# A two-block Perceiver forward pass: the state-space mixer in token halves, late score scaling, and the probabilities' low parts one attention step later

## The chip, the cores and the metric

One core of one Trainium2 chip runs the whole program in one launch. The metric is the device time of that launch in microseconds (us). All inputs start in HBM and the result goes back there.

## What is computed

`x` is 8 sequences of 64 tokens with 512 features, 512 rows in all; `ctx` is 8 x 256 x 128. Six residual layers follow each other, each on a layernormed `x`:

```python
x = x + _L0_xattn_ref(_layernorm(x), ctx_512, Wq, Wkv_expand, Wout)   # 16 heads of 32, causal
x = x + _L0_attn_ref(_layernorm(x), qkv, o_proj, gamma, beta)         # one head of 512, across the 8 sequences' rows
x = x + _L0_ffn_ref(_layernorm(x), w_fc, w_proj)                      # ternary weights, quantised activations
x = x + _L1_xattn_ref(_layernorm(x), ctx_512, Wq, w_kc_q, ...)        # 16 heads, latent K and V with rotation
x = x + _L1_attn_ref(_layernorm(x), delta, alpha, beta, gamma)        # state-space mixer, below
x = x + _L1_ffn_ref(_layernorm(x), Wg, Wu, Wd, Wr, Ag, ..., Bd)       # gated MLP, 8 low-rank experts, top 2

def _L1_attn_ref(x, delta, alpha, beta, gamma):                       # x is (8, 64, 512): time is the first axis
    p = sigmoid(delta) * sigmoid(alpha); q = 1.0 - p
    vander = exp(arange(L) * log(q))
    k = einsum('dnl,dn->dl', p * beta * vander, gamma * scale)
    x_f = rfft(transpose(x, (1, 2, 0)), n=2 * L); k_f = rfft(k, n=2 * L)
    return silu(transpose(irfft(x_f * k_f, n=2 * L)[..., :L], (2, 0, 1)))
```

In the mixer L is 8 and the product of spectra is a causal convolution, so an output row is a sum over eight lags, each lag being a shift by 64 of the 512 rows and a factor per feature.

## The kernel before

**Tiles.** `X` holds the residual stream in SBUF as four token tiles of 128 rows (index t). Each layer normalises the tiles on VectorE (`x_stats`, `scales`, whose reciprocal square root is a chain of eleven or twelve small instructions, then `normalise`, L1369), transposes them on TensorE (`to_features`, L471) and writes them as features x tokens into `XT`. Products with fp32 precision are made from two reduced-precision parts, high and low: ScalarE casts a PSUM bank to the high part (`high`, L1013), VectorE subtracts it from the bank to make the low part (`low`, L1316), and TensorE multiplies three times (`three`, L460 to L462). Bank, high and low are thus a chain of three engines behind nearly every stage. Large weights are split into the two parts in SBUF, the high one by ScalarE, the low one by POOL in pieces of 512 columns (L1816).

**What sets the order.** There is no scheduler: each engine's program is written by hand, and the eight PSUM banks are handed out in the order of `psum_plan`. A bank is taken again only when its last reader has signalled (`begin`, `bank_free`), so a late reader holds up whatever product comes eight turns later. POOL and VectorE wait on each other by semaphores that count.

**Start (first cross attention).** SP loads `x`, the context, the constants and then `wq` (1 MB). TensorE makes context keys and values (K, V: L476, L485), transposes the normalised x (T0), makes queries (q), then for four groups of heads scores S (L508), transposed probabilities PT (L520), outputs O (L532), with folded weights Wqk (L542) put in between. `softmax0_shift` adds the mask with a fixed factor `HD0 ** -0.5`; `softmax0_divide` divides by the sums (L1416, L1418).

**Second cross attention.** 32 steps, one for each of 4 head groups g and 8 batches s, in a software pipeline written out by `attention_step`: step n issues the scores of step n (`sc`), transposes the probabilities of step n - 2 (`ptr`, L786), some folded weights (`wo2`, `w3`, `qr`, `qp`), output products `y3` of the group before, and context products `cc` (L460 with PTW,KVN) for pairs of batches. In step n VectorE takes the maximum of the scores (L1659), makes the low part of ptr(n - 2) (L1316 on PTW) and the reciprocal of the sums (L1667), then the step's other low parts. ScalarE takes the exponentials (L1226), POOL scales the probabilities by the reciprocal (L1877), TensorE transposes them.

```python
                    elif x[0] == "ptr":
                        b = x[2]
                        low(ptw[b % 4][:, 1, :, :].rearrange("p k n -> p (k n)"), x, ptw_high, n - 1,
                            ptw[b % 4][:, 0, :, :].rearrange("p k n -> p (k n)"))
                        if n < NB * G1:
                            dve.wait_ge(*emptied(("sc", n // NB, n % NB)))
                            dve.reciprocal(mxs[:, u + 4:u + 6], mxs[:, u + 2:u + 4]).then_inc(recip_made, 1)
```

**Mixer.** Four more steps (STEPS = 36) drain the pipeline. VectorE and POOL build the lag tiles (a diagonal 128 x 128 matrix per lag and feature chunk c: LAGH, LAGL; L1651, L1886). When all four token tiles have got their y3 (L1374), they are normalised (`NXM`), transposed (T4) and split. `lagged(c)` makes 8 lags x 3 products over up to 512 columns for feature chunk c, ScalarE applies Silu to a bank (L1265), TY transposes back, and VectorE adds a feature chunk of all tokens to X (L1702) and takes its statistics. After chunk 3 the next norm is computed for all tokens (`NX`), then T5, the router (`lt`, `lg`), the experts' inputs (`ug`, `uu`), a chain of small VectorE instructions for the two best experts' masks (L1719 to L1742), and the MLP, 11 chunks f of 128 hidden features (`base`, `expert`, `expert_down`, `down`). POOL splits AGU and all MLP chunks (RING) into low parts.

## Time and profile before

| | |
|---|---|
| three timed runs | 598.81, 600.25 (median), 602.45 us |
| the profiled execution | own time 597.97 us, span 595.8 us |
| granted TensorE clock, mean over the span | 0.983 |
| TensorE busy, with matmuls | 542.0 us (91%), 2802 matmuls |
| VectorE busy | 354.5 us (59%) |
| ScalarE busy | 270.0 us (45%) |
| POOL busy | 156.9 us (26%) |
| chain that ended last | TensorE 60%, VectorE 21%, ScalarE 11%, issue 4%, POOL 3%, DMA 1% |

Engines: PE is TensorE, DVE is VectorE, ACT is ScalarE, POOL is GpSimd, SP issues the DMAs. "Busy" counts neither waiting nor branches. In a timeline row, "[1.42 <-DVE PTW L1316]" is the time for which the engine stood idle just before that row and the instruction that released it; "x4" is the number of like instructions put together in the row. The mean of 0.983 is made of stretches at the higher of the clock's two levels (2.4 GHz, shown as 1.00) and a few at half of it.

### The profile page before, as it was taken

What the parts mean: (1) busy time and instruction counts of PE and PEld (TensorE: products, weight loads), DVE (VectorE), ACT (ScalarE), POOL (GpSimd) and SP (SyncE); (2) the same over time, 40 slices, a digit from 0 to 9 for tenths busy, and PEclk for the clock granted to TensorE, in tenths of its full rate; (3) what the DMA queues carried; (4) which work ended last, traced back from release to release, by engine and by line L of the source; (5) the groups of instructions that cost most, each with busy time, mean ns of one, the idle gap of its engine ahead of it and who ended that gap; (6) DMA issues with size and microseconds to landing.
All of it is one profiled execution on the core that took longest, in us unless ns stands there. A gap on an engine that the chain in (4) does not pass through costs nothing.

```text
span 595.8 us, 7531 instructions
## 1 busy us (share of the span) xinstructions
PE 542.0 (91%) x2802; PEld 430.5 (72%) x2802; DVE 354.5 (59%) x725; ACT 270.0 (45%) x500; POOL 156.9 (26%) x182
## 2 busy tenths in 40 slices
PE   6789999989999998999999898859498999989997
PEld 3556666767788867888888786749476777767775
DVE  5486379878889975654654665871736434444410
ACT  4855303178964346543544535223216545563300
POOL 5500200220754051221121133306020242784000
PEclk9999999999999999999999999968799999999999
DMA  9430133070060305104200203001003322110000
GB/s 348 171 141 2 52 161 141 1 281 3 0 274 2 151 0 191 49 1 150 89 2 1 88 1 110 25 0 50 0 1 156 150 102 98 48 50 1 1 36 36
DMA packets 7380, 47.08 MB, mean 79 GB/s; under 512 B 816, under 2 KB 1072, under 8 KB 4272
## 3 DMA queue, kind: packets, MB, share of 16 engines
q1 hardware_dynamic: 7344, 46.59, 20.7%
q8 instruction: 23, 0.38, 0.3%
q14 instruction: 13, 0.11, 0.0%
HBM read 45.54 MB, written 1.05 MB: 78 GB/s over the span
## 4 chain that ended last, share of the span: by engine, by line
PE 60%; DVE 21%; ACT 11%; issue 4%; POOL 3%; DMA 1%; SPq 0%; DVEq 0%; ACTq 0%
PE bank L460 12%; PE bank L462 11%; PE bank L461 11%; PE bank L542 4%; DVE STG L1756 2%; PE bank L970 2%; PE bank L968 2%; PE bank L969 2%; PE bank L471 2%; PE bank L786 2%; PE bank L710 1%; PE bank L689 1%; PE bank L749 1%; POOL STG L1845 1%; PE bank L532 1%
## 5 line engine op out<-in xcount | busy, mean ns | idle before, releaser
L1877 POOL TENSOR_SCALAR PW<-PW,CONST 128x256 f32<-128x256 f32 x64 | 30.0, 482 | 122.8 <-DVE CONST L1667 112.7
L1816 POOL TENSOR_TENSOR RING<-STG,RING 128x512 fp32r<-128x512 f32 (+1 forms) x33 | 39.5, 1227 | 77.3 <-ACT RING L1253 77.3
L1316 DVE TENSOR_TENSOR PTW<-bank,PTW 128x512 fp32r<-128x512 f32 x32 | 22.1, 690 | 47.0 <-ACT PTW L1013 47.0
L1756 DVE TENSOR_TENSOR STG<-STG,bank 128x512 f32<-128x512 f32 x33 | 22.5, 683 | 36.2 <-ACT STG L1281 36.0
L1226 ACT ACTIVATE PW<-bank,CONST 128x256 f32<-128x256 f32 x32 | 15.2, 475 | 56.1 <-DVE CONST L1659 56.0
L460 PE MATMUL bank<-XT,RING 128*128 128x512 f32 x88 | 35.3, 402 | 4.8 <-POOL RING L1816 2.9
L1845 POOL TENSOR_SCALAR STG<-STG,CONST 128x512 f32<-128x512 f32 x24 | 19.2, 819 | 76.3 <-DVE CONST L1486 76.3
L461 PE MATMUL bank<-XT,RING 128*128 128x512 f32 x88 | 34.3, 390 | 0.0
L462 PE MATMUL bank<-XT,RING 128*128 128x512 f32 x88 | 34.3, 390 | 0.0
L661 PE MATMUL bank<-FCT,XT 128*128 128x512 f32 x128 | 30.6, 393 | 1.9 <-DVE XT L1316 1.9
L460 PE MATMUL bank<-WO,CC 128*128 128x512 f32 x64 | 27.1, 423 | 4.8 <-DVE CC L1316 2.5
L689 PE MATMUL bank<-PJT,HT 128*128 128x512 f32 x128 | 30.4, 394 | 0.9 <-ACT HB L1137 0.7
L661 PEld LDWEIGHTS bank<-FCT,XT 128*128 128x128 f32 x128 | 23.7, 188 | 7.0 <-DVE XT L1316 2.3
L542 PE MATMUL bank<-STG 128*128 128x512 f32 x64 | 28.5, 592 | 0.0
L689 PEld LDWEIGHTS bank<-PJT,HT 128*128 128x128 f32 x128 | 23.7, 188 | 6.5 <-ACT HB L1137 1.1
L1763 DVE TENSOR_TENSOR HS<-STG,HS 128x512 fp32r<-128x512 f32 x22 | 17.4, 790 | 16.6 <-ACT HS L1286 16.6
L1281 ACT ACTIVATE STG<-bank 128x512 f32<-128x512 f32 x33 | 19.6, 594 | 16.1 <-PE bank L462 13.7
L461 PE MATMUL bank<-WO,CC 128*128 128x512 f32 x64 | 25.7, 401 | 0.0
L462 PE MATMUL bank<-WO,CC 128*128 128x512 f32 x64 | 25.6, 400 | 0.0
L1013 ACT CAST XT<-bank 128x512 fp32r<-128x512 f32 x24 | 13.2, 592 | 27.4 <-PE bank L471 27.3
L460 PEld LDWEIGHTS bank<-XT,RING 128*128 128x128 f32 x88 | 16.5, 188 | 11.7 <-DVE STG L1756 6.0
L1286 ACT CAST HS<-STG 128x512 fp32r<-128x512 f32 x22 | 13.7, 621 | 21.6 <-DVE STG L1756 21.6
(305 smaller groups left out, 1563.6 us busy)
## 6 DMA issues: line engine op xcount, KB each, us to landing
STG<-in_queries SPq DMA_DIRECT2D x4, 2176.0 KB, 8.5
STG<-in_mlp SPq DMA_DIRECT2D x11, 704.0 KB, 4.1
STG<-in_values SPq DMA_DIRECT2D x4, 1280.0 KB, 6.8
STG<-in_fc SPq DMA_DIRECT2D x4, 1024.0 KB, 5.8
STG<-in_pj SPq DMA_DIRECT2D x4, 1024.0 KB, 5.0
STG<-in_fold_qk SPq DMA_DIRECT2D x1, 2048.0 KB, 11.7
STG<-in_fold_vo SPq DMA_DIRECT2D x1, 2048.0 KB, 7.6
WDF<-in_wd SPq DMA_DIRECT2D x2, 1024.0 KB, 6.9
```

What stands on the lines that cost most here:

```text
L460: pe.matmul(o, w[0], m[0], start=start, stop=False)
L461: pe.matmul(o, w[0], m[1], start=False, stop=False)
L462: return pe.matmul(o, w[1], m[0], start=False, stop=stop)
L542: last = pe.matmul(o[:, :], raw[:, 512 * k + P * n:512 * k + P * (n + 1)], raw[:, 2048 + 512 * k:2048 + 512 * (k + 1)], start=(k == 0), st ...
L661: last = pe.matmul(o[:, :], xt[:, s, k, P * t:P * (t + 1)], fct[:, k, 512 * n:512 * (n + 1)], start=(k == 0 and s == 0), stop=(k == KC - 1 ...
L689: last = pe.matmul(o[:, :], ht[:, t % 2, s, f, :], pjt[:, f, :], start=(f == 0 and s == 0), stop=(f == F0 // P - 1 and s == 1))
L1281: act.activation(sg[k % 2], psum(x)[:, :], ACT.Silu).then_inc(silu_made, 1)
L1316: dve.tensor_tensor(dst, psum(x)[:, :] if src is None else src, high.bitcast(F32), ALU.subtract).then_inc(*freed(x))
L1756: dve.tensor_tensor(hh[k % 2], sg[k % 2], bank[bank_of[x] + 1][:, :], ALU.mult).then_inc(*freed(x))
L1816: last = pool.tensor_tensor(dst[:, s], raw[:, s], high[:, s].bitcast(F32), ALU.subtract)
L1845: last = pool.tensor_scalar(stg4[:, i, s], stg4[:, i, s], wtot[:, at + 3:at + 4], MAGIC, ALU.mult, ALU.add)
L1877: last = pool.tensor_scalar(pw[:, b % 4, i, :], pw[:, b % 4, i, :], mxs[:, u + 4 + i:u + 5 + i], 1.0, ALU.mult, ALU.mult)
```

## The change

Line numbers of the changed kernel differ: its low part is L1409 and its reciprocal L1768.

**Start.** ScalarE centres x by its mean (Identity with a bias); VectorE makes only the means ahead of it, and the reciprocal deviation is computed later and multiplied into the score scale, one factor per token, in four instructions of 256 columns a group instead of two of 512. The transposes T0 come before V(1) to V(3); ScalarE splits T0 before the key and value blocks. `softmax0_divide(0)` comes before `softmax0_shift(1)`, the exponentials and copies are reordered, and Wqk folds are split in two around O(2) and around O(3) and TO.

**Second layer and first MLP.** `v(0)` and the weight mean `wf` stand before the scores `s1`, half of v(2) ahead of pt1, half behind; T2(0) before y1(2), y1(3); T2(1) and T2(2) in the middle of an up-projection; the rounding of the weights and the signs are moved accordingly.

**Second cross attention.** VectorE works on step n - 1 where it worked on step n. The last drain steps are cut (STEPS = 34), wo2 and y3 of the last group are issued earlier, and all eight lag tiles are built in steps 24 to 27, four on VectorE and four on POOL.

```diff
+            def probs_low(n):
+
+                if n >= 2:
+                    x = ("ptr", (n - 2) // NB, (n - 2) % NB)
+                    dst = ptw[(n - 2) % 4]
+                    low(dst[:, 1, :, :].rearrange("p k n -> p (k n)"), x, ptw_high, n - 1,
+                        dst[:, 0, :, :].rearrange("p k n -> p (k n)"))
+                if n < NB * G1:
+                    u = 16 * (n % 4)
+                    dve.wait_ge(*emptied(("sc", n // NB, n % NB)))
+                    dve.reciprocal(mxs[:, u + 4:u + 6], mxs[:, u + 2:u + 4]).then_inc(recip_made, 1)
 
             for n in range(STEPS):
...
+                if n > 0:
+                    probs_low(n - 1)
...
+                step = n - NB * (G1 - 1)
+                if 0 <= step < KC:
+                    lag_matrices(step % 2, 1 + step // 2 * 2)
+            probs_low(STEPS - 1)
...
-                        low(ptw[b % 4][:, 1, :, :].rearrange("p k n -> p (k n)"), x, ptw_high, n - 1,
-                            ptw[b % 4][:, 0, :, :].rearrange("p k n -> p (k n)"))
-                        if n < NB * G1:
-                            dve.wait_ge(*emptied(("sc", n // NB, n % NB)))
-                            dve.reciprocal(mxs[:, u + 4:u + 6], mxs[:, u + 2:u + 4]).then_inc(recip_made, 1)
```

**Mixer.** Products, Silu, transposes and norms go by halves of 256 tokens. `near` is lags 0 to 3, `far` lags 4 to 7; the first half needs only its own tokens:

```diff
+            output(G1 - 1, 2)
+            contexts(G1 - 1, 3)
+            tokens2(0)
+            tokens2(1)
+            output(G1 - 1, 3)
...
+            for c in range(KC):
+                lag_products(0, c, near, True, True)
+            tokens2(2)
+            tokens2(3)
+            lag_products(1, 0, far, True, False)
+            lag_products(1, 1, far, True, False)
+            mixed(0)
+            mixed(1)
+            lag_products(1, 2, far, True, False)
+            lag_products(1, 3, far, True, False)
...
+            lag_products(1, 0, near, False, True)
+            lag_products(1, 1, near, False, True)
+            lag_products(1, 2, near, False, True)
+            tokens3(0)
+            tokens3(1)
+            lag_products(1, 3, near, False, True)
...
+            base(0, 0, early)
+            mixed(2)
+            mixed(3)
+            base(0, 1, early)
+            base(1, 0, early)
+            base(1, 1, early)
+            tokens3(2)
+            tokens3(3)
+            router_logits(0)
...
+            router_logits(1)
```

All columns times lags are the same as before; the 96 lag matmuls become 144 shorter ones, three per lag and piece. The low parts of MLP chunks 0 and 1 and of AGU move from POOL to VectorE (one instruction each). Three one-element activations load the tables for Silu (behind the split of T4(1)), Exp (behind the copy of the router's logits) and Silu again (behind the router's exponential). ScalarE copies ug and uu to SBUF, and VectorE reads the masks from PSUM.

VectorE, steps 22 and 23 of the second cross attention. A TENSOR_REDUCE is a step's maximum, PTW a low part of transposed probabilities (the bank tells whose: bank6 in the last PTW row of the first piece is ptr(21), bank0 is ptr(20)), RECIPROCAL that of a step's sums. Before:

```order
L1659 TENSOR_REDUCE CONST<-bank7 128x2
L1316 TENSOR_TENSOR PTW0<-bank0,PTW0 128x512
L1667 RECIPROCAL CONST<-CONST 128x2
L1316 TENSOR_TENSOR QP0<-bank1,QP0 128x8x64
L1316 TENSOR_TENSOR QP0<-bank2,QP0 128x8x64
L1316 TENSOR_TENSOR WO2<-bank3,WO2 128x512
L1316 TENSOR_TENSOR CC<-bank4,CC 128x2x4x64
L1659 TENSOR_REDUCE CONST<-bank5 128x2
L1316 TENSOR_TENSOR PTW0<-bank6,PTW0 128x512
L1667 RECIPROCAL CONST<-CONST 128x2
```

Now:

```order
L1775 TENSOR_REDUCE CONST<-bank7 128x2
L1409 TENSOR_TENSOR PTW1<-bank3,PTW1 128x512
L1768 RECIPROCAL CONST<-CONST 128x2
L1409 TENSOR_TENSOR QP0<-bank1,QP0 128x8x64
L1409 TENSOR_TENSOR QP0<-bank2,QP0 128x8x64
L1409 TENSOR_TENSOR WO2<-bank3,WO2 128x512
L1409 TENSOR_TENSOR CC<-bank4,CC 128x2x4x64
L1775 TENSOR_REDUCE CONST<-bank5 128x2
L1409 TENSOR_TENSOR PTW0<-bank0,PTW0 128x512
L1768 RECIPROCAL CONST<-CONST 128x2
```

The places are the same; behind the maximum of step 23 (bank5) now stands the low part of ptr(20) (bank0) and the reciprocal of step 22, which before stood behind the maximum of step 22.

VectorE at the end of that stage, from the last steps on. Before:

```order
L1316 TENSOR_TENSOR PTW<-bank,PTW 128x512
L1316 TENSOR_TENSOR CC<-bank,CC 128x2x4x64
L1651 TENSOR_TENSOR LAGL<-CONST,LAG 128x1024
L1374 TENSOR_TENSOR X<-X,bank 128x512
L1343 BN_STATS CONST<-X 128x6
L1344 BN_AGGR CONST<-CONST 128x2
L1316 TENSOR_TENSOR PTW<-bank,PTW 128x512
L1651 TENSOR_TENSOR LAGL<-CONST,LAG 128x1024
L1374 TENSOR_TENSOR X<-X,bank 128x512
```

Now:

```order
L1462 TENSOR_SCALAR NXM<-X,CONST 128x512 x2
L1409 TENSOR_TENSOR CC<-bank,CC 128x2x4x64
L1409 TENSOR_TENSOR XT<-bank,XT 128x4x128 x2
L1467 TENSOR_TENSOR X<-X,bank 128x512
L1436 BN_STATS CONST<-X 128x6
L1437 BN_AGGR CONST<-CONST 128x2
```

No lag tile is left there, and the first two token tiles are normalised and split before X gets its last additions (the next nine rows left out are another chain of `scales`).

ScalarE in the mixer. Before:

```order
L1013 CAST XT<-bank 128x4x128 x4
L1247 CAST AGU<-STG 128x1056
L1253 CAST RING<-STG 128x1408 x2
L1265 ACT_TABLE_LOAD
L1265 ACTIVATE YM<-bank 128x512 x4
L1013 CAST XT<-bank 128x4x128 x4
L1253 CAST RING<-STG 128x1408
```

Now:

```order
L1080 CAST XT<-bank 128x4x128 x2
L1333 ACT_TABLE_LOAD
L1333 ACTIVATE small<-CONST 128x1
L1336 CAST AGU<-STG 128x1056
L1342 CAST RING<-STG 128x1408 x2
L1327 ACTIVATE YM<-bank 128x2x256 x2
L1080 CAST XT<-bank 128x4x128 x2
L1327 ACTIVATE YM<-bank 128x2x256 x2
L1080 CAST XT<-bank 128x4x128 x2
```

The table is loaded ahead of the casts, and each half's Silu stands between the splits of the token tiles.

## Rows read from the trace of the kernel before

**Rows 1.** Windows by stage: busy time of each engine, granted clock, DMA share, GB/s

```profile
0.00:70.50 70.50, 57.04 (x289) 36.92 (x289) 42.91 (x66) 40.39 (x78) 20.21 (x25) 1.00 0.36 140
226.00:362.00 136.00, 132.40 (x836) 113.33 (x837) 75.73 (x142) 68.11 (x192) 29.50 (x58) 1.00 0.17 63
362.00:402.40 40.40, 28.32 (x151) 23.49 (x149) 30.15 (x66) 13.64 (x32) 8.00 (x12) 0.87 0.13 50
402.40:440.70 38.30, 30.50 (x169) 25.92 (x170) 14.61 (x51) 11.95 (x16) 13.15 (x12) 0.87 0.06 20
440.70:461.90 21.20, 18.56 (x87) 14.22 (x85) 13.84 (x32) 9.87 (x17) 0.00 (x0) 1.00 0.28 114
```

**Rows 2.** Waits of PE: total us, times, longest us

```profile
PE bank L476 <- DMA KVRAW<-in_kv: 5.6, 1, 5.6
PE bank L520 <- DVE PR L1418: 2.2, 1, 2.2
PE bank L786 <- POOL PW L1877: 1.4, 2, 0.7
```

**Rows 3.** Timeline of the start (start us, us), and one DMA issue (us to landing)

```profile
3.76 0.43 SPq L397 DMA_DIRECT2D STG<-in_wq  x1
...
14.57 2.31 POOL L1816 TENSOR_TENSOR WQO<-STG,WQO 128x512 fp32r<-128x512 f32 x1 [6.89 <-DVE WQO L1384]
15.67 2.48 DVE L1316 TENSOR_TENSOR XT<-bank,XT 128x512 fp32r<-128x512 f32 x4
18.39 0.47 PE L460 MATMUL bank<-XT,WQO 128*128 128x512 f32 x1 [3.51 <-DVE XT L1316]
...
STG<-in_wq SPq DMA_DIRECT2D x1, 1024.0 KB, 7.5
```

**Rows 4.** Timeline of second cross attention, steps 22 and 23

```profile
334.85 0.68 DVE L1659 TENSOR_REDUCE CONST<-bank 128x2 f32<-128x512 f32 x1
337.10 0.69 DVE L1316 TENSOR_TENSOR PTW<-bank,PTW 128x512 fp32r<-128x512 f32 x1 [1.57 <-ACT PTW L1013]
337.96 0.94 POOL L1877 TENSOR_SCALAR PW<-PW,CONST 128x256 f32<-128x256 f32 x2 [3.77 <-DVE CONST L1667]
340.09 0.28 PE L786 MATMUL bank<-CONST,PW 128*128 128x128 f32 x1
340.16 0.68 DVE L1659 TENSOR_REDUCE CONST<-bank 128x2 f32<-128x512 f32 x1
```

**Rows 5.** Timeline of PE from the last group's start to the mixer

```profile
369.07 0.39 PE L460 MATMUL bank<-PTW,KVN 128*128 128x256 f32 x1 [1.42 <-DVE PTW L1316]
373.56 0.47 PE L460 MATMUL bank<-WO,CC 128*128 128x512 f32 x1 [2.34 <-DVE WO L1316]
397.06 3.65 PE L471 MATMUL bank<-CONST,NXM 128*128 128x128 f32 x16 [4.48 <-DVE NXM L1369]
```

**Rows 6.** Timeline of lag tiles on POOL and DVE

```profile
377.72 3.76 POOL L1886 TENSOR_TENSOR LAGL<-CONST,LAG 128x1024 fp32r<-128x1024 f32 x2
379.69 2.86 DVE L1651 TENSOR_TENSOR LAGL<-CONST,LAG 128x1024 fp32r<-128x1024 f32 x1
384.59 1.22 DVE L1651 TENSOR_TENSOR LAGL<-CONST,LAG 128x1024 fp32r<-128x1024 f32 x1
```

**Rows 7.** Timeline of the mixer and the router: PE, then ACT

```profile
407.27 0.24 PE L460 MATMUL bank<-XT,LAGH 128*128 128x64 f32 x1
407.57 0.48 PE L460 MATMUL bank<-XT,LAGH 128*128 128x512 f32 x1
...
426.78 3.37 PE L471 MATMUL bank<-CONST,NX 128*128 128x128 f32 x16 [5.95 <-DVE NX L1369]
431.80 0.39 PE L460 MATMUL bank<-XT,AGU 128*8 128x512 f32 x1 [1.65 <-DVE XT L1316]
...
438.10 1.28 ACT L1272 ACT_TABLE_LOAD   x1
439.40 0.23 ACT L1272 ACTIVATE CONST<-CONST 128x32 f32<-128x32 f32 x1
```

More of the change, by code:

```diff
@@ L604, in _, with values1, output1 @@
                 filled(("t", m), last)
+            for n in range(KC):
+                pe.wait_ge(*emptied(("Wvo", n)))
+            def values1(t, k0=0, k1=KC):
+                if k0 == 0:
+                    begin(("v", t))
+                for k in range(k0, k1):
+                    last = three(psum(("v", t))[:, :], [xt[:, s, k, P * t:P * (t + 1)] for s in (0, 1)],
+                                 [wvo[:, s, k, :] for s in (0, 1)], k == 0, k == KC - 1)
+                if k1 == KC:
+                    filled(("v", t), last)
+            def output1(t):
+                pe.wait_ge(*emptied(("v", t)))
+                o = begin(("y1", t))
+                filled(("y1", t), pe.matmul(o[:, :], PT1[:, P * t:P * (t + 1)], vf[:, t, :], start=True, stop=True))
+            values1(0)
+            pe.wait_ge(fc_summed, 4)
+            o = begin(("wf",))
+            filled(("wf",), pe.matmul(o[:, 0:4], ones, parts[:, 0:4], start=True, stop=True))
             for m in range(KC):
@@ L612, in _ @@
             filled(("s1",), last)
[L613 to L631 removed]
             values1(1)
+            values1(2, 0, 2)
             pe.wait_ge(p1_exp, 1)
@@ new lines, in _, with router_logits @@
+            lag_products(1, 1, near, False, True)
[3 more added lines that the diff above has]
+            lag_products(1, 3, near, False, True)
+            def router_logits(h):
+                o = begin(("lt",)) if h == 0 else psum(("lt",))
+                n = slice(HALF * h, HALF * (h + 1))
+                for k in range(KC):
+                    last = three(o[0:E1, n], [agu[:, s, 1024 + E1 * k:1024 + E1 * (k + 1)] for s in (0, 1)],
+                                 [xt[:, s, k, n] for s in (0, 1)], h == 0 and k == 0, k == KC - 1, shared=True)
+                if h == 1:
+                    filled(("lt",), last)
@@ L920, in base @@
                     at = 512 * part + P * k
-                    last = three(o[:, :], [ring[:, f % 3, s, at:at + P] for s in (0, 1)],
-                                 [xt[:, s, k, :] for s in (0, 1)], k == 0, k == KC - 1)
-                if part == 1:
+                    last = three(o[:, n], [ring[:, (f + 1) % 3, s, at:at + P] for s in (0, 1)],
+                                 [xt[:, s, k, n] for s in (0, 1)], n.start == 0 and k == 0, k == KC - 1, shared=True)
+                if part == 1 and n.stop == 2 * HALF:
                     filled(("gu", f, 0), last)
@@ L976, in _ @@
             mask_transposed(1)
-            base(1, 0)
+            base(1, 1, late)
             mask_transposed(2)
@@ L1707, in _ @@
[L1707 to L1712 removed]
+                if n < NB * G1:
+                    x = ("sc", n // NB, n % NB)
+                    dve.wait_ge(*full(x))
+                    dve.tensor_reduce(mxs[:, u:u + 2], psum(x)[:, :].rearrange("p (i k) -> p i k", i=2),
+                                      AX_X, ALU.max, negate=True).then_inc(max_made, 1)
@@ L1713, in _ @@
+            for t in (0, 1):
+                low_tile("T5", t, xt_high, 5 * T + t + 1)
+            mixed_added(2)
+            mixed_added(3)
+            scales(5, 2, 4, 1e-5)
+            normalise(nx, 2, 4)
+            for t in (2, 3):
                 low_tile("T5", t, xt_high, 5 * T + t + 1)
```

501 lines of the change are left out of this document (267 added, 234 removed).

## The prediction

> **What bounds the kernel now.** I read the windows by stage first [rows 1]. TensorE is busy nearly throughout the attention steps (132.40 of 136.00 us, only 3.60 idle) but not at the start (57.04 of 70.50), in the drain between the attention and the first lag product (28.32 of 40.40), in the mixer and router (30.50 of 38.30), nor in the first MLP chunks (18.56 of 21.20). In the last three stages together 22.5 us are idle, and in two of them the granted clock's mean is 0.87 where in the others it is 1.00. So TensorE sets the time, and what can be had is its idle time at three places and the time at half clock beside it. Then the waits of PE [rows 2] and the timelines [rows 3, 4, 5, 7] tell who ends each gap: mostly VectorE, behind a chain bank, cast, low part, or statistics, reciprocal root, normalise. Over the whole run PE waits only 1.4 us for the probabilities that POOL scales [rows 2]: the attention steps have no gap for the late split to fill.
>
> **Start.** Of 13.46 idle us the first 5.6 are the context's landing [rows 2], which stays; 3.51 end with T0's low parts [rows 3], 2.2 with the first softmax's division [rows 2]; some 2.1 are smaller. The change takes the reciprocal root out of the way of the first tiles. What is late next is `wq`: issued at 3.76, 7.5 us to landing, so there at 11.2 [rows 3]; its cast, its low part and T0's low parts stand in a row on VectorE. A two-input instruction of 1024 columns took 1.22 [rows 6], which I take for each of the two first; with the low parts' 2.48 [rows 3] that is 4.9, and POOL's part of wq beside it, of which one piece took 2.31 [rows 3], is about as long. It gives 16.1 where the first query product now starts at 18.39 [rows 3]: 2.2 gained. Dividing group 0 ahead of shifting group 1 takes about as much as a shift away from the 2.2 wait, and the smaller gaps shrink by 1 to 1.5: **-5.3** in all. Twice as many scale-and-mask instructions of half the size cost only their overhead, beside TensorE. Bounds: -8 (all but the landing) and -3 (the first product's gain, little more).
>
> **Second layer, first MLP.** Halves of v(2), T2 inside the up-projections and reordered signs fill gaps that are each under 1.2 us, while VectorE's own chain (out, tokens, scales, statistics) is as long as before. I take **0**, with -2.7 as the far bound.
>
> **Attention steps.** Before, the reciprocal of step 22 follows its own maximum (334.85), the wait of 1.57 for ScalarE's cast, and the low part at 337.10; POOL scales from 337.96 to 338.90, and ptr(22) starts at 340.09 [rows 4]: 1.19 us in hand. Now the reciprocal of step 22 stands behind the maximum of step 23, which starts at 340.16 and ends at 340.84. With the same 0.86 from low part to POOL and 0.94 on POOL the probabilities are ready at 342.6, 3.7 later than before and 2.5 after ptr(22) starts now. In full steps the next maximum comes while TensorE still has several microseconds of folds and products ahead of ptr, so nothing is lost; in the light ones (around each change of group, where no folds are left) the 2.5 us show, since ptr's bank, the cc products of its pair and whatever takes that bank eight turns later all wait. In exchange VectorE no longer stands 1.57 us for the cast in every step, 47 us over 30 steps, but that idle time has no price where TensorE is busy 97% of the stage. Three such passages before step 24 (groups 0, 1, 2) at 2.5: **+7.5**. Bounds: 0 (the maximum comes earlier by VectorE's saved wait and covers it) and +10.
>
> **Step 24 to the first lag product.** 12.1 us of idle time [rows 1], of which 1.42, 2.34 and 4.48 have rows [rows 5]. The lag tiles are built earlier, y3 of the first two tiles is normalised under the other two's products, and only two of four T4 transposes (half of 3.65 us [rows 5], 1.8) stand before the first product. I let all of the 12.1 go, 1.8 more for the transposes and 1.6 for products no longer at half clock (26% of 40.4 us, 10.5, most of it idle; I take 3.2 of products): 15.5. New waits: in steps 24 to 27 both engines build a lag tile in each step. Beside POOL's (3.76 for two) VectorE's took 2.86 us, alone 1.22 [rows 6], 1.64 more. I let one in two or three meet where VectorE is on the path, 1.3; the drain's last ptr again late, 1.0; the norm of the first two tiles and cc(3,3)'s low part ahead of T4's, 1.5. Together 3.8: **-11.7**. Bounds: -15.5 and -6.
> The Trainium skill, page "GPSIMD Engine Reference", section "1. Specifications", says that GpSimd shares its SBUF interfaces with VectorE, and that VectorE instructions with two SBUF inputs contend; the pair of 2.86 and 1.22 agrees with it [rows 6]. By that rule every lag tile of VectorE would meet one of POOL's.
>
> **First lag product to the end of the first chunk (461.9).** Idle are 7.80 and 2.64 us [rows 1]; 5.95 of these are the wait for the last norm, 1.65 that for T5's low parts [rows 7]. The halves put base products of the first 256 tokens and the second half's lag products there. A mean clock of 0.87 over 38.3 us means 26% or 10.0 us at half clock; about 3.8 of them lay in the wait of 5.95, so products ran 6.2 us at half, and 3.1 go. Removed: 13.5. Added: the two T4 transposes, 1.8; 48 more matmuls, three of 64 columns taking 0.30 us from 407.27 to 407.57 [rows 7], less what two halves of one matmul share, 1.4; and three new waits, the Silu of the first half before its transposes (2.6, a bank, two casts of T4 on ScalarE between), T5 of the second half (1.1), and the first expert product behind two masked copies (2.1). Together 9.0: **-4.5**. Bounds: -8 and +2.
> The table loads for Silu and Exp go ahead of their first users. Before, the Exp load of 1.28 us stood between the logits' copy and the exponential, which followed at once at 439.40 [rows 7]; the mask chain becomes shorter by it, inside what is counted above.
> The Trainium skill, "ScalarE: Activation LUTs", section "What ACT_TABLE_LOAD costs", gives about 1283 ns for the load and some 1380 ns of drain, 2.66 us a switch. The load's 1.28 agrees, and the next activation at once does not show the drain [rows 7]; by the page the mask chain would gain 1.3 us more.
>
> **MLP.** Slots shift and POOL has two chunks less; nothing there waited for it in the first chunks. 0.
>
> **Sum.** -5.3 + 0 + 7.5 - 11.7 - 4.5 = -14.0. Against the profiled execution's own 597.97 this is 584.0. That execution is 2.3 us below the median of the runs shown, so against 600.25 it is **586.2**.
>
> **Rivals.**
> A. *The late split is free.* The wait of 1.57 that VectorE loses brings every maximum forward, and ptr(n) is never late. For it: 47 us of VectorE idle time vanish, and full steps have room. Against it: 1.19 us in hand against a shift of 3.7 in the light step [rows 4]. It gives 586.2 - 7.5 = 578.7. Chance 0.17.
> B. *The lag tiles meet in all four steps* on VectorE's path: 4 x 1.64 = 6.6 instead of 1.3 [rows 6], 591. Chance 0.10. It is the page's rule on shared interfaces at its full reach.
> C. *TensorE falls to half clock in the mixer*, because many short waits take the place of few long ones. In two stages of the trace the mean was 0.87 with idle time in them [rows 1]; if half of the mixer's 30 us of products ran at half, up to 13 us come on top: 599. Chance 0.07.
> D. *Slower: the late reciprocal is on the path in every step.* If POOL's scaled probabilities decide each ptr, the loss is per step and not per group. Everything else gains 21.5; from (21.5 + 3) / 30 = 0.82 us a step the kernel is slower by over 0.5%, and at 1.0 it takes 600.25 - 21.5 + 30 = 608.8. For it: the shift of 3.7 us is as long as the light step; against it: in full steps, most of the 30, folds cover it. Chance 0.05.
> E. *The change does not do what it says at the start and in the mixer:* `wq` and the last norm's chain stay last and the new waits eat half of both gains, 5 less: 591 to 592. Chance 0.08.
>
> **How the numbers follow.** The forecast has 0.53. A measurement of this kernel tells about 0.5% (3 us) from no change. Faster: forecast, A, B and E, 0.88, and a little of C: 0.89. Within 0.5%: most of C and a corner of D: 0.06. Slower: 0.05. The range: down to A with a little more at the start, 575; up to B and E with the bounds of the mixer's waits, 595; D and most of C lie outside.
>
> **What would show it.** Right: the first query product at about 16; ptr(22) some 2.5 us later against the maximum of step 22, with PE gaps ended by POOL PW in the light steps (now 1.4 us in all, then about 7); between step 24 and the first lag product under 5 us of idle time; no gap over 3 us in the mixer; Silu and Exp table loads with nothing waiting for them. Wrong: PE idle before L786 as little as before (A); VectorE lag tiles of 2.8 us four times (B); a mean clock under 0.97 (C); a wait for POOL PW in every step (D).

## The result and the profile after

The changed kernel took 593.76 us (median of four runs, 592.70 to 594.98); the kernel before took 600.71 in the same comparison (four runs). The ratio is 0.9886, 95% interval 0.9848 to 0.9923: faster by 6.95 us. The forecast was 586.2, 14.0 us faster; the time lies in the range, but the gain is just under half of the forecast one. The profiled execution of the changed kernel took 593.26 us with a span of 591.1, against 597.97 and 595.8 before: 4.7 less. The profiles show less than the 6.95 because the kernel before was profiled in one of its best executions: in the executions on record its mean clock runs from 0.983 (598.1 us) to 0.972 (602.7 us).

I cut both executions at the same five events: the first product of y0, the first maximum of the second cross attention, ptr(24), the first lag product, and the first expert product of the fourth chunk. The forecast's stages end at 362.0 and 461.9 of the kernel before instead; each of its terms falls into the stage of the same name. Windows of the changed kernel between them, which answer to [rows 1]; columns as there, the mean granted clock stands before DMA share and GB/s:

```profile
0.00:65.20 65.20, 55.99 (x288) 36.41 (x289) 42.79 (x74) 43.17 (x83) 22.27 (x25) 1.00 0.38 151
222.50:353.10 130.60, 121.70 (x760) 103.41 (x758) 69.66 (x131) 62.96 (x175) 23.37 (x51) 0.99 0.18 65
353.10:398.90 45.80, 39.71 (x211) 32.02 (x212) 30.20 (x61) 17.30 (x45) 14.83 (x18) 0.93 0.12 44
398.90:475.40 76.50, 69.85 (x448) 62.17 (x447) 46.05 (x114) 31.54 (x49) 10.02 (x9) 0.96 0.19 70
```

And the kernel before, cut at the same events:

```profile
227.20:349.30 122.10, 119.00 (x760) 102.09 (x759) 67.32 (x128) 62.09 (x175) 23.47 (x50) 1.00 0.19 70
349.30:402.40 53.10, 40.70 (x221) 33.68 (x219) 38.01 (x80) 18.50 (x48) 14.04 (x19) 0.90 0.10 38
402.40:480.10 77.70, 67.12 (x331) 54.78 (x332) 35.16 (x92) 30.76 (x45) 19.68 (x18) 0.93 0.18 68
```

| stage | before | after | difference | forecast |
|---|---|---|---|---|
| start, to y0 | 70.5 | 65.2 | -5.3 | -5.3 |
| second layer, first MLP | 156.7 | 157.3 | +0.6 | 0 |
| attention, to ptr(24) | 122.1 | 130.6 | +8.5 | +7.5 |
| drain, to the first lag product | 53.1 | 45.8 | -7.3 | -11.7 |
| mixer and first MLP chunks | 77.7 | 76.5 | -1.2 | -4.5 |
| rest | 115.7 | 115.7 | 0 | 0 |

The start and the rest came as forecast and the attention nearly so. The drain gives 4.4 less and the mixer 3.3 less. The waits of PE that answer to [rows 2] (total, times, longest):

```profile
PE bank L469 <- DVE PTW L1409: 6.6, 6, 1.7
PE bank L808 <- POOL PW L2004: 4.2, 4, 1.8
PE bank L980 <- DVE STG L1884: 2.6, 1, 2.6
PE bank L534 <- DVE PR L1517: 1.8, 1, 1.8
```

Waits for the low parts PTW and the scaled probabilities PW were 1.4 and 1.4 us and are 6.6 and 4.2. The start, answering to [rows 3]: VectorE has wq at 11.13, its two instructions and T0's low parts end at 16.01, and the first query product follows.

```profile
11.13 1.23 DVE L1477 CAST WQO<-STG 128x2048 fp32r<-128x2048 f32 x1 [1.46 <-DMA STG<-in_wq]
12.39 1.23 DVE L1479 TENSOR_TENSOR WQO<-STG,WQO 128x1024 fp32r<-128x1024 f32 x1
13.53 2.48 DVE L1409 TENSOR_TENSOR XT<-bank,XT 128x512 fp32r<-128x512 f32 x4
...
16.26 0.47 PE L469 MATMUL bank<-XT,WQO 128*128 128x512 f32 x1
```

Steps 22 and 23, answering to [rows 4]: the maximum of step 23, the low part of ptr(20), the reciprocal of step 22, POOL's scaling, and ptr(22), for which PE now waits 1.82 us.

```profile
340.90 0.68 DVE L1775 TENSOR_REDUCE CONST<-bank 128x2 f32<-128x512 f32 x1
341.49 0.68 DVE L1409 TENSOR_TENSOR PTW<-bank,PTW 128x512 fp32r<-128x512 f32 x1
342.09 0.16 DVE L1768 RECIPROCAL CONST<-CONST 128x2 f32<-128x2 f32 x1
342.34 0.93 POOL L2004 TENSOR_SCALAR PW<-PW,CONST 128x256 f32<-128x256 f32 x2 [4.63 <-DVE CONST L1768]
343.33 0.44 PE L808 MATMUL bank<-CONST,PW 128*128 128x128 f32 x2 [1.82 <-POOL PW L2004]
```

The late low part shows in other rows: scores (QR,KR) that wait for a bank until VectorE has read it for PTW, and in the drain context products that wait for the part itself and a product (KVT,QP) that waits for a bank again.

```profile
285.77 0.59 PE L469 MATMUL bank<-QR,KR 64*128 64x512 f32 x2 [1.53 <-DVE PTW L1409]
331.41 0.59 PE L469 MATMUL bank<-QR,KR 64*128 64x512 f32 x2 [1.53 <-DVE PTW L1409]
...
366.96 0.39 PE L469 MATMUL bank<-PTW,KVN 128*128 128x256 f32 x1 [0.96 <-DVE PTW L1409]
372.47 0.38 PE L469 MATMUL bank<-KVT,QP 128*128 128x256 f32 x1 [1.66 <-DVE PTW L1409]
```

Two pairs of lag tiles, answering to [rows 6], overlap: 2.86 on POOL at 352.98 beside VectorE's of 352.85, and 2.53 on VectorE at 363.18 beside POOL's of 362.73. In both the one that started second is the long one.

```profile
352.98 2.86 POOL L2012 TENSOR_TENSOR LAGH<-CONST,LAG 128x1024 fp32r<-128x1024 f32 x1
362.73 1.90 POOL L2012 TENSOR_TENSOR LAGH<-CONST,LAG 128x1024 fp32r<-128x1024 f32 x1
...
349.51 1.22 DVE L1749 TENSOR_TENSOR LAGH<-CONST,LAG 128x1024 fp32r<-128x1024 f32 x1
352.85 1.24 DVE L1749 TENSOR_TENSOR LAGL<-CONST,LAG 128x1024 fp32r<-128x1024 f32 x1
363.18 2.53 DVE L1749 TENSOR_TENSOR LAGL<-CONST,LAG 128x1024 fp32r<-128x1024 f32 x1
```

The mixer, answering to [rows 7]: the waits of 5.95 and 1.65 are gone, in their place stand one of 2.69 before the first early base product, one of 0.96 before the transposes T5 of the second half and one of 2.57 before the second expert product.

```profile
420.92 0.35 PE L469 MATMUL bank<-XT,RING 128*128 128x256 f32 x1 [2.69 <-DVE XT L1409]
...
452.15 0.62 PE L980 MATMUL bank<-UM,RING 128*128 128x512 f32 x1 [2.57 <-DVE STG L1884]
```

### The profile page after: what moved, and what is told of

Same layout as the page of the kernel before. It is cut to its first block, busy times and chain, and to the rows that moved or that the text cites. A ratio compares the mean times of both kernels' runs of the same rounds, so it can differ in the third digit from the quotient of the medians.

```text
span 591.1 us, 7760 instructions
## 1 busy us (share of the span) xinstructions
PE 546.1 (92%) x2910; PEld 436.7 (74%) x2910; DVE 360.4 (61%) x739; ACT 273.5 (46%) x508; POOL 150.3 (25%) x173
## 4 chain that ended last, share of the span: by engine, by line
PE 57%; DVE 26%; ACT 8%; issue 5%; POOL 2%; DMA 1%; SPq 0%; DVEq 0%; ACTq 0%; POOLq 0%
PE bank L469 11%; PE bank L471 10%; PE bank L470 10%; PE bank L558 3%; PE bank L683 2%; DVE STG L1884 2%; PE bank L1013 2%; PE bank L1012 2%; PE bank L1011 2%; PE bank L480 2%; DVE CONST L1568 2%; PE bank L732 2%; PE bank L771 2%; DVE CONST L1775 1%; PE bank L808 1%
## 5 line engine op out<-in xcount | busy, mean ns | idle before, releaser
L1943 POOL TENSOR_TENSOR RING<-STG,RING 128x512 fp32r<-128x512 f32 (+1 forms) x27 | 32.5, 1229 | 97.0 <-ACT RING L1342 54.0
L469 PE MATMUL bank<-XT,RING 128*128 128x512 f32 (+1 forms) x104 | 38.6, 372 | 7.1 <-POOL RING L1943 2.8
L471 PE MATMUL bank<-XT,RING 128*128 128x512 f32 (+1 forms) x104 | 37.5, 360 | 0.0
L470 PE MATMUL bank<-XT,RING 128*128 128x512 f32 (+1 forms) x104 | 37.4, 360 | 0.0
L1467 DVE TENSOR_TENSOR X<-X,bank 128x512 f32<-128x512 f32 x24 | 16.4, 684 | 28.7 <-PE bank L471 25.0
L469 PEld LDWEIGHTS bank<-XT,RING 128*128 128x128 f32 x104 | 20.0, 192 | 13.2 <-DVE STG L1884 5.2
L1080 ACT CAST CC<-bank 128x512 fp32r<-128x512 f32 x16 | 9.5, 592 | 33.5 <-PE bank L471 33.5
L1775 DVE TENSOR_REDUCE CONST<-bank 128x2 f32<-128x512 f32 x32 | 21.8, 684 | 4.4 <-PE bank L471 4.0
```

Source lines behind the costliest of these rows:

```text
L469: pe.matmul(o, w[0], m[0], start=start, stop=False, skip_group_check=shared)
L470: pe.matmul(o, w[0], m[1], start=False, stop=False, skip_group_check=shared)
L471: return pe.matmul(o, w[1], m[0], start=False, stop=stop, skip_group_check=shared)
L1775: dve.tensor_reduce(mxs[:, u:u + 2], psum(x)[:, :].rearrange("p (i k) -> p i k", i=2), AX_X, ALU.max, negate=True).then_inc(max_made, 1)
L1943: last = pool.tensor_tensor(dst[:, s], raw[:, s], high[:, s].bitcast(F32), ALU.subtract)
```

## The experiments

Every kernel was run in turn with the kernel before; the ratio to it is given with its interval, and times are medians. "The attention" and so on are the stages of the table, cut at the same events in each profile.

**1. The whole late split undone.** In the changed kernel, VectorE's order of the kernel before:

```diff
-                if n > 0:
-                    probs_low(n - 1)
+                probs_low(n)
...
-            probs_low(STEPS - 1)
```

> The changed kernel with one thing undone: in step n VectorE again makes the low part of ptr(n-2) and the reciprocal of step n, right behind the maximum of step n. Everything else of the change stays (start, mixer in halves, lag tiles in steps 24 to 27, cut drain). Theory L (the late low part and reciprocal are what ate the gain: waits for PTW 6.6 and for PW 4.2 us in the changed kernel's trace, and the half-clock stretches behind them): waits of PE for PTW low parts and PW fall under 4 us together, the attention up to ptr(24) takes 6 to 9 us less, and the time is 581 to 586. Rival M (the steps are longer for another reason, such as the lag tiles or the earlier wo2 and y3, and VectorE's order is worth nothing): 592 to 595, with the waits moved to other tiles.

590.13 us, ratio 0.9826 (0.9788 to 0.9863). The attention took 122.0 us, 8.6 less, as theory L said (6 to 9), but the drain 51.5 instead of 45.8, so that only 3.6 us are left and the time lies between the two ranges that I had given. Windows of the attention and the drain:

```profile
222.90:344.90 122.00, 118.75 (x759) 102.03 (x759) 68.69 (x128) 60.77 (x170) 25.33 (x51) 1.00 0.19 70
344.90:396.40 51.50, 42.02 (x212) 34.58 (x211) 33.26 (x64) 18.71 (x50) 14.08 (x17) 0.87 0.11 39
```

In the drain 9.5 us are idle, 4.1 of them in one wait for a context low part, and the mean clock is 0.87. VectorE in steps 24 to 26 shows why: the lag tiles stand in its program between a step's low parts and the next maximum, and beside POOL's they take up to 2.75 us; the wait of 1.56 for ScalarE's cast comes on top.

```profile
342.89 2.75 DVE L1749 TENSOR_TENSOR LAGH<-CONST,LAG 128x1024 fp32r<-128x1024 f32 x1
...
347.81 0.69 DVE L1409 TENSOR_TENSOR PTW<-bank,PTW 128x512 fp32r<-128x512 f32 x1 [1.56 <-ACT PTW L1080]
```

**2. The late split alone**, in the kernel before (low part of ptr(n-3) and reciprocal of step n-1 behind the maximum of step n, nothing else):

```diff
                         dve.tensor_reduce(mxs[:, u:u + 2], psum(x)[:, :].rearrange("p (i k) -> p i k", i=2),
                                           AX_X, ALU.max, negate=True).then_inc(max_made, 1)
+                        if n > 0:
+                            probs_low(n - 1)
+                            sums_inverted(n - 1)
...
```

> The kernel before with one thing done: VectorE's low part of ptr(n-3) and reciprocal of step n-1 behind the maximum of step n; start, lag tiles and mixer as before. Theory L: ptr(24) comes 8 to 9 us later than in the kernel before, with nothing gained later, so 607 to 612. Rival M: within 2 us of the kernel before, 599 to 602.

611.47 us, ratio 1.0182 (1.0151 to 1.0213), slower. The attention took 130.2 us instead of 122.1. Of the 10 us timed the profile gives 8 to this stage; its start is also 4.8 us longer, with two stretches at half clock (6.8 and 3.4 us) where no edit touches it, so the other 2 stay open. Done alone, the late split is a loss; it was carried by the other parts.

**3 and 4. The halves of the late split apart.** `sums_inverted` is the reciprocal taken out of `probs_low`. Third:

```diff
                 if n > 0:
                     probs_low(n - 1)
+                sums_inverted(n)
```

> The changed kernel, where VectorE makes the low part of ptr(n-3) behind the maximum of step n, as the change has it, but then the reciprocal of step n itself instead of that of step n-1. If the late reciprocal is the costly half (probabilities ready 3.7 us later), waits for PW vanish and the time is 585 to 589; if the late low part is (context products and banks wait for it), waits for PTW stay near 6.6 us and the time is 590 to 594.

588.35 us, ratio 0.9799 (0.9766 to 0.9832). The attention took 127.0 us and the drain 44.1. Fourth:

```diff
-                if n > 0:
-                    probs_low(n - 1)
+                probs_low(n)
+                if n > 0:
+                    sums_inverted(n - 1)
```

> The other half: low part of ptr(n-2) behind the maximum of step n, reciprocal one step late. If the late reciprocal is the costly half: 590 to 594, waits for PW at least 4 us. If the late low part is: 585 to 589, waits for PTW gone. The two halves' losses should add up to that between the changed kernel and the one with both undone, unless they hide each other.

606.44 us, ratio 1.0103 (1.0074 to 1.0132), slower. The attention took 143.7 us. The waits of PE in the fourth (total, times, longest), and in the third:

```profile
PE bank L808 <- POOL PW L2007: 22.7, 15, 3.9
```

```profile
PE bank L469 <- DVE PTW L1409: 6.2, 6, 1.7
```

Against 122 us the late low part costs 5.0, the late reciprocal with an early low part 21.7, and both together 8.6. They do not add up, and none of the two answers that I had written down holds: the third has the fast time of one and the PTW waits of the other, the fourth lies above both ranges. Of the 21.7, 14.4 are idle time; the rest is the same products, with 13.7 us of the stage at half clock. The reciprocal of step n-1 costs by what stands ahead of it: behind a low part that waits 1.56 us for the cast (fourth) ptr waits for it 15 times, behind one that mostly waits for nothing (the change) four times. So the late low part pays back most of what the late reciprocal costs, but neither is needed: with both early the attention takes 122.0.

**5. Early up to step 23, late low parts from step 24.**

```diff
-                if n > 0:
-                    probs_low(n - 1)
+                if n < NB * (G1 - 1):
+                    probs_low(n)
+                elif n > NB * (G1 - 1):
+                    probs_low(n - 1)
+                sums_inverted(n)
```

> The changed kernel with the low parts early (ptr(n-2) in step n) up to step 23 and late (ptr(n-3)) from step 24 on, where VectorE also builds lag tiles; the reciprocal is always that of the step itself. From the stages of the first runs: attention up to ptr(24) as in the early version (122 us), then 44 to the first lag product as in the late version with the early reciprocal. If the two stages' prices are independent, it takes 588.35 - 5 = 583 to 584.5. Rival: the late low parts gain in the drain only because the steps before were late as well (the pipeline starts the drain in another phase); then the drain costs 48 to 51 us and the time is 588 to 591.

586.77 us, ratio 0.9768 (0.9731 to 0.9804). The attention took 122.1 us, the drain 45.8. The profiled start was 2.4 longer than elsewhere (3.4 us at half clock in it). Between the two expectations: the attention's price is there in full, and the drain is at the changed kernel's value, not at the 44 of the third, and far from the 51.5 of the first.

**6. The mixer: TY of the second half ahead of the first early base product.**

```diff
+            mixed(2)
+            mixed(3)
             for t in (0, 1):
                 pe.wait_ge(*emptied(("T5", t)))
             base(0, 0, early)
-            mixed(2)
-            mixed(3)
```

> The changed kernel with one move in TensorE's program: the transposes TY of the mixer's second half (mixed(2), mixed(3)) ahead of the first early base product, where TensorE now waits 2.69 us for T5's low parts. My theory of the mixer: the wait costs itself and the half clock (3.4 us long) that the trace shows right behind it, and the second half's norm starts 4 us too late. Then the wait falls to about 1.5, the one of 0.96 before T5(2) goes, and 1.5 to 4 us are gained against the changed kernel: 590 to 592.5. Rival: the chain of Silu, T5 splits and norm is the bound whatever TensorE does in between: under 0.7 us of difference.

589.18 us, ratio 0.9810 (0.9775 to 0.9845): 4.6 less than the changed kernel. The stage, which was 76.5:

```profile
397.40:470.30 72.90, 68.31 (x449) 60.45 (x448) 45.94 (x114) 31.59 (x49) 10.07 (x9) 0.98 0.20 73
```

It took 72.9. Idle time fell from 6.65 to 4.59 us (window less busy), 2.1 of the 3.6 gained; the other 1.5 are busy time of the same matmuls, at a mean clock of 0.98 instead of 0.96. The gain was more than the 1.5 to 4 that I expected; of the 4.6, 0.9 and 0.7 lie in the attention and the drain, which this edit does not touch and which have a stretch at half clock less here, and the rest behind the mixer is 0.7 longer. All eight profiles with the old order (the changed kernel, experiments 1, 3, 4, 5, 7, 8 and 9) have a stretch at half clock behind the first early base product; the four with the new one (6 and 10 to 12) have none there. In place of the one wait of 2.69:

```profile
417.53 1.06 PE L480 MATMUL bank<-CONST,YM 128*128 128x128 f32 x8 [0.73 <-issue]
419.49 0.36 PE L469 MATMUL bank<-XT,RING 128*128 128x256 f32 x1 [0.89 <-DVE XT L1409]
```

**7. All lag tiles on POOL**, one in each of steps 24 to 31:

```diff
-                step = n - NB * (G1 - 1)
-                if 0 <= step < KC:
-                    lag_matrices(step % 2, 1 + step // 2 * 2)
...
-                if 0 <= step < KC:
-                    k, c = step % 2, step // 2 * 2
+                if 0 <= step < 2 * KC:
+                    k, c = step % 2, step // 2
```

> The changed kernel with all eight lag tiles on POOL, one in each of steps 24 to 31, none on VectorE. In the changed kernel VectorE's tiles took 1.22, 1.24, 1.22 and 2.53 us and POOL's 2.86, 1.89, 1.90 and 1.90. Theory: VectorE's four tiles (6.2 us) lie on the chain of low parts that TensorE waits for in steps 24 to 29, so 2 to 5 us are gained: 589 to 592. Rival: POOL's tile of 1.9 now stands before the scaling of the next step's probabilities in eight steps, and the waits for PW grow by as much: 593 to 597.

590.23 us, ratio 0.9822 (0.9788 to 0.9856): 3.5 less, and the drain took 42.8 instead of 45.8. Here too a stretch at half clock is missing, as in experiments 6 and 9, where the same drain as the changed kernel's took 45.1; like with like the tiles cost 2.3. PE's waits for PW stayed at 4.1 us, so POOL has the time; VectorE does not.

**8. The start: the deviation computed first**, as in the kernel before:

```diff
...
-                dve.wait_ge(x_stat, t + 1)
-                dve.tensor_scalar(lnb[:, t:t + 1], mv[:, t, 0:1], -1.0, None, ALU.mult).then_inc(x_mean, 1)
+            scales(0, 0, T, 1e-5)
+            normalise(n0, 0, T)
+            dve.tensor_scalar(lna, rs[:, 0, :], 0.0, HD0 ** -0.5, ALU.mult, ALU.add)
...
```

ScalarE's centring and the later reciprocal deviation go with it.

> The changed kernel with its first part undone: VectorE computes the reciprocal deviation and normalises x before the first transposes, ScalarE centres nothing, and the factor of the scores is the constant again (as a column of the same value). The rest of the start (transposes before V, split folds, order of softmax) stays. Theory: the late deviation is worth the 2.2 us by which the first query product came earlier, and the rest of the 5.3 us of the start is the reordering: 595 to 597. Rival: wq's landing and split set the first query product either way, and nothing changes: 593 to 594.5.

595.19 us, ratio 0.9914 (0.9880 to 0.9948), 1.4 more than the changed kernel; in the profile y0 starts at 67.3 instead of 65.2, 2.1 later. The intervals of the ratios overlap, so it is the stage that shows it: of the start's 5.3 us the late deviation is 2.1, and what is left, 3.2, I put down to the reordering. VectorE's cast of wq then starts at 13.23, as before, and not at 11.13.

**9. Tables loaded at their first user:**

```diff
-            act.activation(small[:, 32:33], minus_magic, ACT.Silu)
...
-            act.activation(small[:, 33:34], minus_magic, ACT.Exp)
...
-            act.activation(small[:, 34:35], minus_magic, ACT.Silu)
```

> The changed kernel without the three one-element activations, so that each table is loaded at its first user: Silu before the first half's YM, Exp before the router's exponential, Silu before the first gate. Theory: only the Exp load stands on the masks' chain, 1.28 us, and the first base products behind cover a part; the first Silu load delays YM by 1.28, which the second half's lag products cover: 0 to 1.5 us more than the changed kernel. If a switch costs 2.66 us (the Trainium skill, ScalarE: Activation LUTs, What ACT_TABLE_LOAD costs), the exponential starts 2.66 us behind the copy of the logits and not 1.3.

594.91 us, ratio 0.9904 (0.9875 to 0.9933), 1.2 more than the changed kernel, inside the intervals. ScalarE between the copy of the router's logits and its exponential, here and then in the changed kernel:

```profile
438.24 0.19 ACT L1084 COPY CONST<-bank 128x32 f32<-128x32 f32 x1
438.45 1.28 ACT L1363 ACT_TABLE_LOAD   x1
439.74 0.23 ACT L1363 ACTIVATE CONST<-CONST 128x32 f32<-128x32 f32 x1
```

```profile
437.89 0.19 ACT L1084 COPY CONST<-bank 128x32 f32<-128x32 f32 x1
438.56 0.23 ACT L1365 ACTIVATE CONST<-CONST 128x32 f32<-128x32 f32 x1 [0.48 <-DVE CONST L1848]
```

The exponential starts 1.31 us after the copy's end with the load between, 0.48 after it without (there it waits for VectorE). The page "ScalarE: Activation LUTs" of the Trainium skill (section "What ACT_TABLE_LOAD costs") gives 2.66 us for a switch, of which 1.28 is the load; here the load is 1.28 and what follows starts at once, so the measurement decides for 1.3.

**10 to 12. The versions that beat both.** Experiments 5, 6 and 7 together:

> The three edits that gained, together: low parts early up to step 23 and late from 24 with the reciprocal always of the step itself, all lag tiles on POOL, the transposes TY of the second half ahead of the first early base product. By stages: start 65.3, second layer and first MLP 157.2, attention to ptr(24) 122.1, drain 42 to 44, mixer to the end of the second chunk 72.9, MLP 116.4: a span of 576 to 578, so 578 to 580 timed. If the parts overlap (the drain's gain from the late low parts was only the lag tiles' cover), 581 to 584.

579.01 us, ratio 0.9642 (0.9607 to 0.9678), as forecast. The same with early low parts in all steps (1, 6 and 7):

> The same with the low parts early in all steps, as in the kernel before. It tells whether the late low part is worth anything once VectorE builds no lag tiles. Theory: the early version lost 5.7 us in the drain (51.5 against 45.8) only because lag tiles of 2.75 us stood before its low parts, so that without them it equals the mixed version within 1 us. Rival: the late low part is worth 3 us or more in the drain by itself, since VectorE does not stand 1.56 us for ScalarE's cast there; then this one takes 3 us more than the mixed version.

578.29 us, ratio 0.9632 (0.9597 to 0.9666). Attention, drain and mixer of this one:

```profile
222.70:344.70 122.00, 118.74 (x759) 102.00 (x759) 67.36 (x128) 62.04 (x175) 25.32 (x51) 1.00 0.19 70
344.70:386.40 41.70, 36.47 (x213) 30.34 (x212) 26.56 (x59) 17.66 (x46) 19.63 (x21) 1.00 0.13 48
386.40:459.20 72.80, 68.19 (x448) 60.34 (x447) 45.98 (x114) 31.57 (x49) 10.03 (x9) 0.98 0.20 73
```

The attention is at 122.0, the drain at 41.7, the mixer at 72.8. The drain has 5.2 us idle where the changed kernel's had 6.1, but 36.47 busy instead of 39.71, at a mean clock of 1.00 instead of 0.93: most of its gain is clock. With the lag tiles away from VectorE, the late low part is worth nothing (1.1 us less drain without it); in the changed kernel it was cover for them. Against experiment 1, which has the same order on VectorE but its lag tiles still there, the drain is 9.8 us shorter. Last, on top of this one, the reciprocal ahead of the low part, and a low part of the MLP one place later:

```diff
             def probs_low(n):
+                if n < NB * G1:
+                    u = 16 * (n % 4)
+                    dve.wait_ge(*emptied(("sc", n // NB, n % NB)))
+                    dve.reciprocal(mxs[:, u + 4:u + 6], mxs[:, u + 2:u + 4]).then_inc(recip_made, 1)
                 if n >= 2:
...
-            gated_low(0)
...
                 gated(k)
+                if k == 1:
+                    gated_low(0)
                 gated_low(k)
```

> The version with early low parts, all lag tiles on POOL and TY first, with two further moves on VectorE: the reciprocal of step n ahead of the low part of ptr(n-2) (it waits only for the exponentials of the step, 0.6 us less than the low part, which waits for ScalarE's cast), and the low part of the first gated chunk behind the gating of the second. Theory: the first wait for PW (1.52 us) shrinks by about 0.7 and so do steps whose ptr comes close; the wait of 2.57 for the second gate shrinks by 0.6: 577 to 578. Rival: since PE waits for PW only once in this version and the reciprocal only moves inside a wait that VectorE has anyway, nothing but the 0.6 is left: 577.5 to 578.5, the same.

578.76 us, ratio 0.9641 (0.9606 to 0.9675): the same as the one before. In the profile up to ptr(8) the steps took 35.0 instead of 36.2 and the wait for PW fell from 1.52 to 0.45, but the wait of 2.57 for the second gate only to 2.55; a gain of 1 us is less than these runs can tell.

## Why the prediction was half right

Two stages came as forecast and two did not. The steps that failed are, in the drain, the size of the new waits and the clock, and in the mixer the clock, behind a wait that came at another place than I had put it.

**Start.** Right in size and in its first step: 16.1 for the first query product, measured 16.26; -5.3, measured -5.3, of which experiment 8 gives 2.1 to the late deviation where I had 2.2. The rest came another way: PE's wait for a softmax's division is not gone, it stands later (1.76 at 57.54, before 2.25 at 38.12), and instead waits of 1.42, 0.36 and 0.29 behind ScalarE's copies are gone.

**Attention.** Right in size: +7.5, measured +8.5. ptr(22) was to come 2.5 later against the maximum of step 22; it came 2.8 later (8.01 us after that maximum's start, 5.24 before). Against experiment 1, where only this order differs, ptr falls behind at three places, as I had said: by 2.4 us up to ptr(11), 4.7 up to ptr(19), 8.0 at ptr(21). Experiment 8 has the same order, no stretch at half clock there, and took 129.7, so about 0.9 of the 8.5 is clock. But that 2.5 fits each passage is in part luck, for I priced the late reciprocal alone: PE waited 4.2 us for PW, not about 7, and in the stage 4.5 us for PTW. Experiment 3 shows that a late low part alone costs 5.0 with the reciprocal on time, mostly because a bank stays taken until it is read (1.53 before scores twice), and experiment 4 that the late reciprocal alone would have cost 21.7, 0.9 a step over 24 steps. That was rival D, slower than before, which would have come true had the low part been left in its place.

**Drain.** The step that failed first: -11.7, measured -7.3. "I let all of the 12.1 go ... and 1.6 for products no longer at half clock", with 3.8 of new waits. The idle time is 6.1 and not 3.8: behind the late low parts stand waits of 0.96 and 1.66 where the kernel before had one of 1.42, and VectorE's lag tiles cost 2.3 to 3.0 (experiment 7) where I had 1.3. That is not rival B (6.6): two of the four pairs overlapped, as I had let "one in two or three meet", and VectorE's tile was the long one in one of them; the tiles also stand ahead of low parts when they meet nothing. With the tiles on POOL and the low parts early the drain took 41.7 (experiment 11), and my forecast comes to 41.4. The clock did not come back either, and I had misread it: "most of it idle; I take 3.2 of products" is wrong, of the 10.2 us at half clock before, 7.1 were products, and 5.5 still are, so 0.8 came back and not 1.6.

```profile
388.70:392.10 3.40, 3.40 (x10) 2.66 (x9) 2.70 (x11) 0.00 (x0) 0.00 (x0) 0.51 0.00 0
395.60:402.40 6.80, 3.68 (x17) 3.33 (x17) 3.85 (x8) 3.42 (x6) 0.02 (x1) 0.50 0.00 0
```

**Mixer.** -4.5, measured -1.2. The three new waits came in the size listed: 2.6, 1.1 and 2.1 forecast, 2.69, 0.96 and 2.57 measured. For the first that is luck: I had put it behind Silu, before the transposes of the first half, where PE waits for nothing; the 2.69 stand behind T5's low parts, before the first early base product. What failed is the sentence "products ran 6.2 us at half, and 3.1 go": 6.3 us of products were at half clock before,

```profile
402.40:405.80 3.40, 3.40 (x9) 2.98 (x10) 0.00 (x0) 3.38 (x3) 3.40 (x4) 0.50 0.02 5
422.90:429.70 6.80, 2.92 (x14) 2.92 (x15) 5.70 (x24) 1.24 (x3) 0.00 (x0) 0.50 0.00 0
```

and 6.8 are in the changed kernel, in two new stretches behind the waits of 2.69 and 2.57, so nothing came back. Experiment 6 shows which of them matters: with the transposes first, the wait of 2.69 and the stretch behind it are gone and the stage takes 72.9, where my forecast comes to 73.2. The stretch behind the 2.57 cost nothing: experiments 3, 5 and 7 have the same mixer without it, and it took 76.7 to 76.8 us against the changed kernel's 76.5.

**The sum.** The stages miss by 1.0 + 0.6 + 4.4 + 3.3 = 9.3 us; the profile gained 4.7 instead of 14.0. In both failing stages I credited a clock that would stay at its upper level, 4.7 us in all, and about 0.5 came back; from the attention on the kernel before had 20.5 us at half clock, the changed one 17.0. Rival C was that effect and I gave it 0.07, only as a whole mixer at half clock; its sign, a mean clock under 0.97, showed in the mixer (0.96) and the drain (0.93). The rest is lag tiles on VectorE and late low parts in the drain. With the late split undone, the tiles on POOL and the transposes first (experiment 11) the kernel took 578.3, and the forecast without its 7.5 for the attention is 578.7. A, which gives that same figure, did not come: it had the late split for free. E's figure was nearer than the forecast, but not its reason: `wq` and the last norm's chain did not stay last.

## What to carry to other kernels

A wait of TensorE can be worth more than its length when the granted clock falls behind it: taking a wait of 2.69 down to two of under 1 gave 3.6, not 2.1. But do not count every stretch at half clock as half its length: compare kernels that share the stage. Here stretches of 3.4 us cost their stage between nothing and 0.9 us where only the clock differed (next section).

When a change moves a low part or a reciprocal by one pipeline step, price each instruction by what it stands behind on its engine: the late reciprocal cost 21.7 us behind an early low part and 3.6 (8.6 less 5.0) behind a late one. And before reordering an engine around a piece of extra work, look for an idle engine that can take it: with the lag tiles on POOL the reordering of VectorE had nothing left to hide.

## What the runs showed of the hardware

The granted clock fell to its lower level shortly after single waits of TensorE and not only after long ones: in the changed kernel in four stretches, behind waits of 1.53 (331.41), 1.66 (372.47), 2.69 (420.92) and 2.57 (452.15). Their windows (columns as above; the clock, 0.50 in each, stands before the DMA share):

```profile
332.90:336.30 3.40, 3.40 (x14) 2.50 (x14) 2.92 (x5) 1.39 (x4) 0.00 (x0) 0.50 0.00 0
373.90:380.70 6.80, 5.52 (x16) 4.08 (x14) 2.13 (x5) 1.50 (x5) 0.93 (x2) 0.50 0.48 198
421.70:425.10 3.40, 3.40 (x18) 3.40 (x17) 0.97 (x2) 0.00 (x0) 0.00 (x0) 0.50 0.00 0
452.40:455.80 3.40, 3.40 (x9) 2.62 (x9) 1.49 (x3) 2.65 (x6) 0.00 (x0) 0.50 1.04 426
```

Which waits bring it on was not settled: in the profiles of experiments 1, 3 to 7 and 9 to 12 it also fell once in the MLP, near the wait of about 2.2 us for a RING tile, and in the kernel before, the changed one and experiments 2 and 8 it did not, with the same wait there.

What a stretch of 3.4 us costs can be read where kernels share a stage and only one has it. The attention of the changed kernel and of experiment 9 (one stretch) took 130.6 and 130.7, that of experiments 6 and 8 (none) 129.7 both. The drain of the changed kernel and experiment 8 (6.8 us at half clock) took 45.8, that of 6 and 9 (3.4) 45.1. The MLP behind the mixer took 116.3 to 116.5 with one and 115.7 without. The mixer took as long with its second stretch as without. So 0.9, 0.7, 0.7 and 0, where half of 3.4 would be 1.7: part of it is taken out of idle time behind. Two of these windows, the attention of experiment 6 and the mixer of experiment 3:

```profile
222.60:352.30 129.70, 120.19 (x760) 102.31 (x759) 69.43 (x131) 63.08 (x175) 23.51 (x51) 1.00 0.18 66
393.60:470.20 76.60, 68.64 (x448) 60.53 (x447) 46.04 (x114) 31.54 (x49) 10.03 (x9) 0.98 0.19 69
```

Of two lag tiles built by VectorE and POOL at once, the one that started second was the long one, in all 23 overlapping pairs of these traces. It ended 1.08 us behind the first where it was VectorE's (alone 1.22) and 1.75 or 1.76 behind it where it was POOL's (alone 1.90), so it ran little before the first was done. The first took 1.90 on POOL, as alone, and 1.24 to 1.49 on VectorE. The 2.53 on VectorE and the 2.86 on POOL in the changed kernel are one of each kind.
